# An AdaLN transformer block on one core: projections, attention tiles and bulk loads of the last batch put into other slots

## The chip, the cores and the metric

The kernel runs on one core of a Trainium2 chip. The metric is device time of one execution in microseconds; of several executions the median counts. PE is the matrix engine, DVE, ACT and POOL the vector, scalar and GpSimd engines, SP the engine that only issues transfers (DMAs) and waits. All data are float32.

## The reference

Four sequences of 512 tokens with 512 channels go through one block: a modulated layer norm, causal attention with 32 heads of 16 channels, a gated residual, a second modulated norm, and a linear layer with four active low-rank experts and a second gated residual.

```python
mod = (_silu(c) @ wmod).reshape(4, 6, 1, -1)
sa, ca, ga, sb, cb, gb = (mod[:, i] for i in range(6))
ga, gb = ((2 * (g >= 0) - 1) * max(abs(g), 0.25) for g in (ga, gb))
h = layernorm(x) * (1 + ca) + sa
q, k, v = (h @ W.T + b for W, b in ((Wq, bq), (Wk, bk), (Wv, bv)))       # 32 heads of 16
att = softmax(causal(q @ k.T / 4))
x = x + ga * ((att @ v) @ Wo.T + bo)
h = layernorm(x) * (1 + cb) + sb
y = h @ W_base.T + b_base + sum over 4 experts e of 2 * alpha[e] * (h @ A[e].T) @ B[e].T
alpha = softmax(log(prior + 1e-12) + h @ router_W.T + router_b)          # over the active experts
out = x + gb * y
```

## The kernel before

**Phase A, attention.** Work goes in 16 *units*: four batches, in each four units of eight heads (unit 0 to 3, `o` in the code; one unit needs the 128 columns of Q and K that hold its heads). A unit has 12 *slots* (`k` 0 to 11). In each slot PE makes, of the unit at hand, transposed scores (L429, `pe_score_part`) that ACT turns into exponentials (L657), and, of the **next** unit, score rows (L413, `pe_max_part`) of which DVE takes the row maxima (L703, the costliest work of DVE). POOL masks the diagonal blocks after every third slot (L822).

The maxima go into the scores by an extra contraction row. PE turns them after slots 1 and 7 (L452), ACT copies them to MT (L648), and SP writes them with two small transfers into QS (`QS<-MT`, L954, `sp_max_rows`). The pair that SP sends after slot 1 serves slots 6 to 11 of the same unit, that after slot 7 serves slots 0 to 5 of the next unit; in slots 0 and 6 PE waits for it (L423, semaphore s_mrow). PE multiplies exponentials and V in slots 1, 3, 7 and 9 (L469, 16 matmuls each time: one "PV group"), and turns the result (L480).

**Projections.** Two projections are computed as a *pair* in 24 *steps* which `pair_groups` spreads over slots, a Q and a K (L490) or two tiles of V (L494). When a Q/K pair has ended, the slot behind (`ended`) has it evicted by ACT (L609) and DVE (L739), and SP copies it in six Q and six K transfers of 128 KB to the rows that the matmuls read (L947, `sp_heads`; in code order `sp_slot` first calls `sp_max_rows` where a slot has it, then `sp_heads`). A unit's Q and K rows are due at slot 0 of the unit before it (L409, `wait_rows`). In units 0 and 1 the pair takes slots 10, 11, 12, 14 (12 and 14 are slots 0 and 2 of the next unit) and its transfers go out in slot 3.

**Singles** are pieces of PE work that sit in one slot each, at its end. In the last batch (`LAST`, flag `last`) they are "t", one of the attention *tiles*: four turns of attention output that came back from DRAM (L511), split by ACT (L642) and DVE (L748) for the output product; and "m", the modulation that is still due (L518, from wm_late). Projections, tiles and modulation share two PSUM banks and are counted by `fill_base` and `s_pjf`.

**POOL's bulk loads in the last batch:** attention output of a finished batch (`load_attention`, 1 MB), Wo (`load_late`, two transfers into raw_wo, which lies over the Q/K buffers QE and KE and so waits for the last Q/K rows), and wm_late (four transfers, twice). ACT and POOL split Wo into two parts (`act_late`, `pool_late`).

**Order of the work.** Every engine runs its own hand-written order of slots and does nothing out of order: an instruction that waits holds all behind it on its engine, SP's transfers too. The last batch begins at slot SPLIT of its unit 0. Unit 3 of the last batch has no next unit, so PE fills it with the output product (L1099). Phase B (from `pe_phase_b`) follows with the rest of the block.

In the last batch before, the slots hold:

```
unit 0: V pair 1 in 4, 5; V pair 2 in 6, 8; Q/K of unit 3 in 10, 11 and in 0, 2 of unit 1
unit 1: tiles 0 to 3 of batch 0 in 4, 5, 6, 8
unit 2: tiles of batch 1 in 5, 6, 10, 11; m2 in 7, m3 in 8
unit 3: m4 in 1, m5 in 2; output product
```

## Time and profile before

| | us |
|---|---|
| median of three executions | 565.98 |
| these executions | 563.87, 565.98, 569.62 |
| the profiled execution, its own time | 568.53 |
| its span (first to last instruction) | 566.8 |
| last batch, slot 0 of unit 1 to slot 0 of unit 2 | 365.83 to 388.49 |
| last batch, slot 0 of unit 2 to slot 0 of unit 3 | 388.49 to 416.93 |

Times in the profile count from the first instruction. PEclk is the clock that was granted to PE as a share of its full 2.4 GHz (on the page in tenths); 0.50 is the lower of its two levels, 1.2 GHz. A stretch that spans a change shows a mean. Where a row of the timeline ends in square brackets, the engine stood idle before it, for the time given, until the named work ended. "PEld" is the weight load that goes ahead of each matmul.

### The profile page before, as it was taken

To read this page: it belongs to the slowest core of one execution; us is meant where nothing else is said; L and a number is where in the kernel's file an instruction comes from. 1 tells how busy PE (TensorE), PEld (TensorE's weight loads), DVE (VectorE), ACT (ScalarE), POOL (GpSimd) and SP (SyncE) were. 2 spreads that over 40 slices of the span, in tenths; PEclk is the share of its full clock that TensorE was granted. 3 is DMA by queue.
4 is the path that set the end of the run, shared out by engine and by line. 5 is a ranking of instruction groups with operands and counts; after the bars stand their busy time and mean duration, and the time that the engine had idled before them with its cause. 6 is when DMAs were issued, how large, how long until landed. Compare 5 with 4: busy or idle time off the path is not lost.

```text
span 566.8 us, 12796 instructions
## 1 busy us (share of the span) xinstructions
PE 523.6 (92%) x4556; PEld 367.1 (65%) x4556; DVE 455.6 (80%) x1495; ACT 311.4 (55%) x611; POOL 199.9 (35%) x392
## 2 busy tenths in 40 slices
PE   2788899999999999999999999999999988999995
PEld 0477675666767567667666676754545676878884
DVE  4757889889987988998998888797664789789754
ACT  6601467667666766765767666575664362324140
POOL 2257134432322623232262322226445771322200
PEclk9978799999999999999999999997589998999999
DMA  8722454772763848548285594586675631406122
GB/s 274 267 91 95 74 61 63 145 111 56 102 84 52 113 123 108 74 62 114 51 107 74 66 120 70 81 153 153 240 258 115 199 111 45 138 5 157 11 75 75
DMA packets 46869, 61.96 MB, mean 109 GB/s; under 512 B 9012, under 2 KB 24692, under 8 KB 46806
## 3 DMA queue, kind: packets, MB, share of 16 engines
q1 hardware_dynamic: 42742, 49.34, 47.3%
q0 software_dynamic: 4064, 11.80, 6.0%
q8 instruction: 37, 0.61, 0.5%
q14 instruction: 26, 0.21, 0.2%
HBM read 26.91 MB, written 8.66 MB: 63 GB/s over the span
## 4 chain that ended last, share of the span: by engine, by line
PE 68%; DVE 9%; issue 4%; ACT 3%; POOL 2%; DMA 2%; SPq 1%; ACTq 0%; DVEq 0%
PE bank L490 13%; PE bank L469 12%; PE bank L1099 12%; PE bank L494 8%; PE bank L413 8%; PE bank L429 7%; PE bank L480 3%; DVE bank L703 2%; ACT PR L657 2%; DMA KS<-KE 1%; PE bank L1092 1%; PE bank L452 1%; SPq L947 1%; PE bank L1145 1%; POOL PR L822 1%
## 5 line engine op out<-in xcount | busy, mean ns | idle before, releaser
L703 DVE CUSTOM_DVE_ANT_0 bank<-bank,tri 128x512 f32<-128x512 f32 (+3 forms) x512 | 241.4, 511 | 43.6 <-PE bank L413 39.4
L657 ACT ACTIVATE PR<-bank 128x512 f32<-128x512 f32 (+1 forms) x384 | 192.0, 528 | 81.3 <-PE bank L429 77.7
L822 POOL TENSOR_SCALAR_AFFINE_SELECT PR<-PR 128x256 f32<-128x256 f32 x256 | 98.1, 419 | 244.9 <-ACT PR L657 244.9
L413 PE MATMUL bank<-KS,QS 48*128 48x512 f32 (+3 forms) x512 | 144.1, 345 | 7.2 <-DVE MB L703 3.5
L429 PE MATMUL bank<-QS,KS 50*128 50x512 f32 (+3 forms) x512 | 138.8, 356 | 2.2 <-ACT PR L657 2.0
L490 PE MATMUL bank<-HT,WQ 64*128 64x512 f32 (+1 forms) x372 | 110.9, 408 | 2.5 <-DVE HT L1610 2.3
L490 PE MATMUL bank<-HT,WK 64*128 64x512 f32 (+1 forms) x372 | 109.8, 406 | 0.0
L413 PEld LDWEIGHTS bank<-KS,QS 48*128 48x128 f32 x512 | 90.1, 195 | 27.8 <-issue 13.0
L429 PEld LDWEIGHTS bank<-QS,KS 50*128 50x128 f32 x512 | 82.9, 191 | 16.7 <-ACT PR L657 10.1
L469 PE MATMUL bank<-PR,V 128*17 128x512 f32 (+3 forms) x1024 | 85.3, 453 | 0.0
L490 PEld LDWEIGHTS bank<-HT,WQ 64*128 64x128 f32 (+1 forms) x372 | 63.2, 190 | 13.8 <-PE bank L490 4.1
L494 PE MATMUL bank<-WV,HT 64*128 64x256 f32 x768 | 64.2, 297 | 7.9 <-DVE KE L739 3.2
L703 DVE DVE_READ_ACCUMULATOR2_ANT MB<- 128x1 f32 x512 | 71.6, 140 | 0.0
L494 PEld LDWEIGHTS bank<-WV,HT 64*128 64x128 f32 x768 | 56.3, 196 | 13.8 <-issue 5.4
L490 PEld LDWEIGHTS bank<-HT,WK 64*128 64x128 f32 (+1 forms) x372 | 63.5, 191 | 2.2
L469 PEld LDWEIGHTS bank<-PR,V 128*17 128x17 f32 x1024 | 24.2, 99 | 51.5 <-issue 47.7
L1099 PE MATMUL bank<-WB,H 128*128 128x512 f32 x192 | 48.5, 403 | 0.0
L1099 PE MATMUL bank<-WO,AT 128*128 128x512 f32 x192 | 48.2, 399 | 0.0
L1099 PEld LDWEIGHTS bank<-WB,H 128*128 128x128 f32 x192 | 36.1, 193 | 7.5
L1099 PEld LDWEIGHTS bank<-WO,AT 128*128 128x128 f32 x192 | 34.9, 188 | 8.2 <-issue 0.9
L663 ACT ACTIVATE OE<-bank 128x512 f32<-128x512 f32 x32 | 19.1, 598 | 25.9 <-PE bank L480 20.1
L1419 POOL TENSOR_TENSOR X<-X,GBO 128x512 f32<-128x512 f32 x16 | 21.3, 1336 | 18.0 <-DMA X<-in_x 17.9
(139 smaller groups left out, 576.2 us busy)
## 6 DMA issues: line engine op xcount, KB each, us to landing
QS<-QE SPq DMA_DIRECT2D x84, 128.0 KB, 4.5
KS<-KE SPq DMA_DIRECT2D x84, 128.0 KB, 6.8
ao_dram<-AO SPq DMA_DIRECT2D x16, 256.0 KB, 3.5
AON<-ao_dram POOLq DMA_DIRECT2D x4, 1024.0 KB, 6.5
wm_late<-in_wmod POOLq DMA_DIRECT2D x8, 512.0 KB, 7.5
X<-in_x SPq DMA_DIRECT2D x16, 256.0 KB, 4.3
out<-T SPq DMA_DIRECT2D x16, 256.0 KB, 2.1
XH<-in_x SPq DMA_DIRECT2D x3, 1024.0 KB, 7.2
```

The costliest lines, as they stand in the source:

```text
L413: mm = nc.tensor.matmul(MX[ring_bank[entry]][:, off:off + n], QS[rows(h, 48), f, j, qb * 128:(qb + 1) * 128], KS[rows(h, 48), f, j, 0:n], ...
L429: mm = nc.tensor.matmul(ST[h][:, off:off + n], KS[rows(h, 50), f, j, i * 128:(i + 1) * 128], QS[rows(h, 50), f, j, 128 * i:L], start=True, ...
L469: mm = nc.tensor.matmul(PO[32 * h4:32 * h4 + VW, 128 * i:L], V[:, i, head, :], PR[:, gi, h4, BLK_OFF[i]:BLK_OFF[i] + L - 128 * i], start=( ...
L480: mm = nc.tensor.transpose(MX[ring_bank[entry]][:, qb * 128:(qb + 1) * 128], OE[:, qb * 128:(qb + 1) * 128], ident[:, :])
L490: return nc.tensor.matmul(dst[:, :], W[wi][tile, kt, arg * 128:(arg + 1) * 128], HT[hi][tile, kt, :], start=start, stop=stop)
L494: return nc.tensor.matmul(dst[:, 0:256], HT[hi][tile, kt, tt * 128:(tt + 1) * 128], WV[wi][tile, kt, vh * 256:(vh + 1) * 256], start=start ...
L657: nc.scalar.activation(PR[:, gi, 2 * h + jj, FILL_OFF[s]:FILL_OFF[s] + n], ST[h][:, 0:n], ACT.Exp, scale=HD ** -0.5).then_inc(s_ex[h], 1)
L663: nc.scalar.activation(OE[:, :], PO[:, :], ACT.Copy).then_inc(s_oe, 1)
L703: last = nc.vector.tensor_tensor_reduce(out=bank_[:, off:off + n], in0=bank_[:, off:off + n], in1=tri[:, L - n:L], scale=1.0, scalar=NEG, ...
L822: last = nc.gpsimd.affine_select(out=part, in_=part, compare_op=ALU.is_ge, fill=0.0, base=0, pattern=[[0, 2], [1, 128]], channel_multiplie ...
L1099: mm = nc.tensor.matmul(dst[:, :], act_parts[hi][:, kt, tt * 128:(tt + 1) * 128], w_parts[wi][:, kt, :], start=(kt == 0 and n == 0), stop= ...
L1419: nc.gpsimd.tensor_tensor(X1[:, n % 2, tt, :], X1[:, n % 2, tt, :], GBO[:, :], ALU.add).then_inc(s_xb, 1)
```

## The change

The flag `last` takes effect from slot 4 of the last batch's unit 0 instead of slot 8. From there:

```
unit 0: V pair 1 in 4, 5; Q/K of unit 3 in 6, 8, 10, 11
unit 1: V pair 2 in 4, 5, 6; tiles 0, 1, 2 of batch 0 in 8, 10, 11
unit 2: tile 3 of batch 0 in 0; m2 in 4, m3 in 6; tiles of batch 1 in 5, 8, 10, 11
unit 3: as before
```

POOL's loads of raw_wo and of the first half of wm_late move from slot 0 of unit 2 to slot 7 of unit 1, the second half of wm_late from slot 9 to 7 of unit 2, the third attention load from slot 10 to 6. The two parts of Wo are made in slot 11 of unit 1 and slots 0 to 2 of unit 2 (before: slots 3 to 6 for ACT and 4 to 7 for POOL). The first gate is made in slot 6 of unit 2 instead of 9, stored in 8 instead of 9 and read back in 9 instead of 11. The counts of the fills follow.

```diff
@@ -48,15 +48,17 @@
 COST = {"q": 12, "k": 12, "v": 12, "x": 4, "t": 4, "m": 16}
 PAIR_STEPS = 24
 ROOM = (9, 11, 6)
-SPLIT = 8
+SPLIT = 4
 RING = 3
 FIRST_HEADS = ((0, 1), (1, 2), (2, 4))
 FILLS_0 = 10
 FILLS_B = 20
-UNIT_FILLS = ((0, 6, 12, 16), (0, 6, 10, 16))
-LAST = {1: {4: ("t", (0, 0)), 5: ("t", (0, 1)), 6: ("t", (0, 2)), 8: ("t", (0, 3))},
-        2: {5: ("t", (1, 0)), 6: ("t", (1, 1)), 7: ("m", 2), 8: ("m", 3), 10: ("t", (1, 2)), 11: ("t", (1, 3))},
+UNIT_FILLS = ((0, 6, 12, 16), (0, 4, 9, 16))
+LAST = {1: {8: ("t", (0, 0)), 10: ("t", (0, 1)), 11: ("t", (0, 2))},
+        2: {0: ("t", (0, 3)), 4: ("m", 2), 5: ("t", (1, 0)), 6: ("m", 3), 8: ("t", (1, 1)), 10: ("t", (1, 2)),
+            11: ("t", (1, 3))},
         3: {1: ("m", 4), 2: ("m", 5)}}
+LAST_V = (1, 2, (4, 5, 6))
 
 
 def fill_base(o, last):
@@ -71,7 +73,7 @@
 
     for o, singles in LAST.items():
         if (kind, arg) in singles.values():
-            return fill_base(o, True) + FILLS_B * (B - 1) + list(singles.values()).index((kind, arg))
+            return fill_base(o, True) + FILLS_B * (B - 1) + 2 * (o == 1) + list(singles.values()).index((kind, arg))
 
 
 def unit_of(oo, arg):
@@ -103,20 +105,25 @@
                 ((("v", (0, 2)), ("v", (0, 3))), 4, spread([(4, 0), (5, 0), (6, 0)])),
                 ((("q", 2), ("k", 2)), 6, spread([(8, 0), (9, 0), (10, 0), (11, 0)]))]
     u = o % FT
-    if last and u:
+    if last and u > 1:
         return []
     groups = []
-    for n, (vh, tt, slots) in enumerate(V_PAIRS[u]):
+    for n, (vh, tt, slots) in enumerate((V_PAIRS[0][:1], (LAST_V,))[u] if last else V_PAIRS[u]):
         groups.append(((("v", (vh, tt)), ("v", (vh, tt + 1))), 2 * n, spread([(k, h) for k in slots for h in range(2)])))
+    if last:
+        return groups if u else groups + [((("q", FT - 1), ("k", FT - 1)), 2,
+                                           spread([(k, h) for k in (6, 8, 10, 11) for h in range(2)]))]
     f = (u + 3) % FT
     slots = (8, 10, 11, 12, 14) if u > 1 else (10, 11, 12, 14)
     groups.append(((("q", f), ("k", f)), 4 if u < 2 else 2, spread([(k, h) for k in slots for h in range(2)])))
     return groups
 
 
-def pair_number(kinds, o):
+def pair_number(kinds, o, last):
 
     kind, arg = kinds[0]
+    if last and 0 <= o < 2:
+        return (0, 2)[o] + 4 + (kind == "q")
     if o < 0:
         return 2 * arg - 1 if kind == "q" else arg[1]
     before = (0, 3, 4, 6)[o % FT] + 8 * (o // FT) + 4
@@ -145,7 +152,7 @@
     if o % FT == 1 and not last and o >= 0:
         return [("x", kt, offset) for kt, offset in X_SLOTS.get(k, ())]
     if last and o >= 1:
-        return [(*LAST[o][k], list(LAST[o]).index(k))] if k in LAST[o] else []
+        return [(*LAST[o][k], 2 * (o == 1) + list(LAST[o]).index(k))] if k in LAST[o] else []
     return []
 
 
@@ -462,7 +469,7 @@
                 pe.wait_ge(s_mask, at(b, 16, 2 * g + 2))
                 pe.wait_ge(s_oe, at(b, 8, g))
                 for n in range(2):
-                    pe.wait_ge(s_pjf[n], at(b, 10, 10 * bb + (FILLS_0 - 2) // 2 + (0 if f < 2 else 3)))
+                    pe.wait_ge(s_pjf[n], at(b, 10, 10 * bb + (FILLS_0 - 2) // 2 + (0 if f < 2 else 4 if b + bb == B - 1 else 3)))
             for i in blocks:
                 for h4 in range(4):
                     head = 8 * f + 4 * (h4 // 2) + 2 * gi + h4 % 2
@@ -528,7 +535,7 @@
                     pe.wait_ge(s_ald[arg[0]], 16)
                 pe_single(pe, b, kind, arg, fill_base(o, last) + offset)
 
-        def pe_pair_step(pe, b, kinds, oo, fill, n):
+        def pe_pair_step(pe, b, kinds, oo, fill, n, last=False):
 
 
             if n == 0:
@@ -537,7 +544,7 @@
                 if oo == -1:
                     pe.wait_ge(s_wlo, 3 if kinds[0][0] == "v" else 5)
             if n == PAIR_STEPS // 2:
-                pe.wait_ge(s_half, at(b, 16, 2 * pair_number(kinds, oo) + 2))
+                pe.wait_ge(s_half, at(b, 16, 2 * pair_number(kinds, oo, last) + 2))
             early, p = n < PAIR_STEPS // 2, n % (PAIR_STEPS // 2)
             if kinds[0] == ("q", 0) and early and p % 3 == 0:
                 pe.wait_ge(s_hl, at(b, 4, 4 * (oo // 4) + 5 + p // 3))
@@ -552,7 +559,7 @@
 
         def pe_steps(pe, b, o, k, half, last):
             for kinds, oo, fill, n in steps_at(o, k, half, last):
-                pe_pair_step(pe, b, kinds, oo, fill, n)
+                pe_pair_step(pe, b, kinds, oo, fill, n, last)
 
         def pe_visit(pe, b, o, k, final, first):
 
@@ -677,8 +684,8 @@
                 act_max_rows(act, b, 2 * o + 1)
             if k == 7 and not final:
                 act_max_rows(act, b, 2 * o + 2)
-            if last and o == 2 and 3 <= k < 3 + KT:
-                act_late(act, 0, k - 3)
+            if last and LATE.get((o, k)) is not None:
+                act_late(act, 0, LATE[o, k])
 
         def act_aux(act, b, kind, arg, fill, oo):
             if kind in "qk":
@@ -798,7 +805,7 @@
                     dve_aux(dve, b, kind, arg, fill, oo)
             if final and k in DVE_W:
                 dve_step(dve, ("W", 0, DVE_W.index(k)))
-            if last and (o, k) == (2, 9):
+            if last and (o, k) == (2, 6):
                 dve_gate(dve, 0)
             if final and k == 3:
                 dve_gate(dve, 1)
@@ -858,24 +865,24 @@
             for op, n, tt in norm_at(b, o, k - 1):
                 if op == "aggregate":
                     pool_rstd(pool, n, 0)
-            if last and o == 2 and 4 <= k < 4 + KT:
-                pool_late(pool, 0, k - 4)
+            if last and LATE.get((o, k)) is not None:
+                pool_late(pool, 0, LATE[o, k])
             if last and o in (1, 2) and k == 0:
                 for h in range(2):
                     pool.wait_ge(s_st_[h], 12 * (4 * b + o))
                 load_attention(pool, o - 1)
-            if last and (o, k) == (2, 0):
+            if last and (o, k) == (1, 7):
                 wait_rows(pool, b, 3)
                 for half in range(2):
                     load_late(pool, 0, half)
-            if last and (o, k) in ((2, 0), (2, 9)):
-                cols = 2 * (1 + k // 9) * D
-                if k:
+            if last and (o, k) in ((1, 7), (2, 7)):
+                cols = 2 * o * D
+                if o == 2:
                     pool.wait_ge(s_pj, late_fill("m", 3) + 1)
                 for kt in range(KT):
                     pool.dma_start(wm_late[:, kt, :], wmod[kt * 128:(kt + 1) * 128, cols:cols + 2 * D])\
                         .then_inc(s_wml[kt], 16)
-            if last and (o, k) == (2, 10):
+            if last and (o, k) == (2, 6):
                 pool.wait_ge(s_pj, late_fill("t", (0, KT - 1)) + 1)
                 load_attention(pool, 2)
 
@@ -986,9 +993,9 @@
                 sp_load_x(sp, b + o // FT, 2)
             if 4 * b + o in GATHER_UNITS and k == 8:
                 sp_gather_expert(sp, GATHER_UNITS.index(4 * b + o))
+            if last and (o, k) == (2, 8):
+                sp_store_gate(sp, 0)
             if last and (o, k) == (2, 9):
-                sp_store_gate(sp, 0)
-            if last and (o, k) == (2, 11):
                 sp.wait_ge(s_ll, KT)
                 sp_load_gate(sp, 0, 0)
                 sp_load_gate(sp, 0, 1)
@@ -1017,6 +1024,7 @@
                 slot(eng, B - 1, n // SLOTS, n % SLOTS, last=True)
 
 
+        LATE = {(1, 11): 0, (2, 0): 1, (2, 1): 2, (2, 2): 3}
         SLICES = [(WQ, 0, 128), (WK, 0, 128), (WV, 0, D), (WQ, 128, D), (WK, 128, D)]
         FIRST_V = (("v", (0, 0)), ("v", (0, 1)))
         raw_of = {id(W): r for W, r in zip((WQ, WK, WV), raw_w)}
```

## Rows read from the trace of the kernel before

**Rows 1.** The page: busy time of PE, and its clock in 40 slices

```profile
PE 523.6 (92%) x4556; PEld 367.1 (65%) x4556; DVE 455.6 (80%) x1495; ACT 311.4 (55%) x611; POOL 199.9 (35%) x392
...
PEclk9978799999999999999999999997589998999999
```

**Rows 2.** Stretches: unit 3 of one batch, units 0 and 2 of the last

```profile
core 0: us, PE busy (x) PEld busy (x) DVE busy (x) ACT busy (x) POOL busy (x), PEclk, DMA share, GB/s
...
322.90:345.36 22.46, 22.40 (x236) 15.16 (x236) 19.33 (x74) 15.31 (x32) 5.93 (x16) 1.00 0.66 87
345.36:370.47 25.11, 24.44 (x282) 17.42 (x282) 19.96 (x74) 15.96 (x34) 6.68 (x17) 1.00 0.58 83
...
394.38:422.15 27.77, 26.81 (x223) 14.21 (x225) 19.59 (x75) 17.98 (x38) 14.74 (x27) 0.68 0.71 252
```

**Rows 3.** Stretches of the last batch, same columns

```profile
374.20:380.00 5.80, 4.89 (x37) 3.25 (x36) 5.64 (x21) 5.43 (x11) 1.48 (x4) 1.00 0.93 132
...
386.00:388.50 2.50, 1.67 (x13) 0.93 (x9) 2.48 (x12) 2.11 (x5) 0.22 (x1) 0.98 0.74 141
388.50:396.00 7.50, 7.15 (x36) 3.81 (x37) 5.16 (x22) 3.28 (x7) 6.57 (x17) 0.50 0.41 144
396.00:408.90 12.90, 12.90 (x67) 6.84 (x69) 8.80 (x34) 8.98 (x17) 7.54 (x12) 0.50 0.81 287
...
419.10:422.50 3.40, 3.40 (x35) 1.16 (x37) 1.91 (x8) 1.35 (x3) 0.00 (x0) 0.50 0.97 339
```

**Rows 4.** Timeline of SP, last batch: start, us, line, transfer, count

```profile
373.41 3.78 SPq L947 DMA_DIRECT2D QS<-QE  x6
377.24 3.82 SPq L947 DMA_DIRECT2D KS<-KE  x6
...
420.42 1.18 SPq L1450 DMA_DIRECT2D GT<-gate_dram  x2
422.15 1.27 SPq L954 DMA_DIRECT2D QS<-MT  x2
```

**Rows 5.** Chain that ended last, in order of time: start, us, what

```profile
363.84 0.98 PE bank L490 x8
...
380.47 7.93 DMA KS<-KE
```

**Rows 6.** Timeline of PE: start, us, line, matmul, count, idle before and releaser

```profile
358.19 0.88 PE L494 MATMUL bank<-WV,HT 64*128 64x256 f32 x12
...
365.83 0.40 PE L413 MATMUL bank<-KS,QS 48*128 48x512 f32 x1
...
371.35 0.39 PE L490 MATMUL bank<-HT,WK 64*128 64x512 f32 x1
...
374.95 0.66 PE L511 MATMUL bank<-ident,AON 128*128 128x128 f32 x4
...
377.01 0.50 PE L413 MATMUL bank<-KS,QS 48*128 48x512 f32 x1
...
380.04 1.27 PE L469 MATMUL bank<-PR,V 128*17 128x512 f32 x16
...
388.49 0.76 PE L413 MATMUL bank<-KS,QS 48*128 48x512 f32 x1 [0.70 <-DMA KS<-KE]
...
391.38 2.33 PE L469 MATMUL bank<-PR,V 128*17 128x512 f32 x16
...
403.58 0.79 PE L413 MATMUL bank<-KS,QS 48*128 48x512 f32 x1
...
416.93 0.74 PE L429 MATMUL bank<-QS,KS 50*128 50x512 f32 x2
```

**Rows 7.** Timeline of the weight loads, slot 6 of unit 3, same columns

```profile
431.92 0.18 PEld L429 LDWEIGHTS bank<-QS,KS 50*128 50x128 f32 x2 [0.36 <-DMA QS<-MT]
```

**Rows 8.** Transfers in 40 slices of 367 to 374: POOL's attention load, alone

```profile
GB/s 0 0 0 0 0 0 0 0 0 0 0 164 164 0 0 70 140 94 140 351 515 421 398 398 374 421 421 421 515 421 301 252 173 23 0 0 0 0 0 0
```

**Rows 9.** The page's transfers: KB each, median us to landing

```profile
wm_late<-in_wmod POOLq DMA_DIRECT2D x8, 512.0 KB, 7.5
```

## The prediction

> **What bounds the kernel now.** I read the page first: PE is busy 92% of the span, and its clock line has digits well under 9 three quarters of the way through [rows 1]. So I cut the attention phase by unit, and then the last batch more finely. A unit at full clock takes 22.46 us, 25.11 where it holds two V pairs (unit 0); unit 2 of the last batch takes 27.77 at a mean clock of 0.68 [rows 2]. In the fine cut the reader sees the clock at 1.00 while three attention tiles are turned, at 0.98 in 386.0 to 388.5, then at 0.50 (1.2 GHz) from 388.5 to 408.9 and once more in 419.1 to 422.5 [rows 3]. Ahead of the first fall, slots 10 and 11 gave PE only scores and maxima while DVE was busy 2.48 of 2.50 us: PE waited. There the chain of waits runs through SP: the K rows of unit 3 landed 7.93 us after their last issue at 380.47, and PE waited 0.70 us for them [rows 4 to 6]. What bounds this stretch is thus DVE in unit 1 and the slow clock in unit 2.
>
> **The change, part by part.** Times are on the scale of the profiled execution.
>
> *Projection steps.* The second V pair leaves unit 0: 6 of its 24 steps (12 matmuls) take 0.88 us, so 3.5 us in all [rows 6]. The Q/K pair takes 0.98 us for 4 steps [rows 5], 5.9 us in all; half of it stood in slots 10 and 11 of unit 0, now all does (slots 6, 8, 10, 11): 2.9 us more. Unit 0 gets 0.6 us shorter, so slot 0 of unit 1 starts at 365.2 (before 365.83). From there to slot 6 it was 11.2 us (377.01). Off come the other half of Q/K (2.9) and two attention tiles (0.66 each), on come 15 of the 24 V steps (2.2): 9.2 us, so slot 6 is reached at 374.4 [rows 6].
>
> *The transfers behind the Q/K pair.* This step costs most. Until now the pair ended in slot 2 of unit 1: its last matmul starts at 371.35 and the first Q row is issued at 373.41, 2.1 us later; six Q and six K issues hold SP until 381.1, 7.6 us, and the last row lands at 388.4: 15.0 us from first issue to last landing [rows 4 to 6]. SP had sent the maxima of slot 1 (two small QS<-MT transfers, sp_max_rows) ahead of them. Now the pair ends in slot 11 of unit 0, so sp_slot issues the twelve transfers in slot 0 of unit 1, and the maxima of slot 1, which the scores of slot 6 wait for (L423), come after them on the same queue. First issue 365.2 + 1.9 = 367.1, rows landed by 382.1, maxima issued from 374.7 to 376.0. Does a small transfer wait for the large ones ahead of it? The trace has a case: maxima issued at 422.15 behind two gate loads reached PE only at 431.92, 9.8 us later, and PE had waited for them [rows 4, 7]. The bound below is thus the end of their issue, 376.0 (a wait of 1.6 us). The bound above is the rows' landing plus POOL's 1 MB load of attention rows, which is issued in slot 0 of unit 1 before as now, but so far ran ahead of the Q/K rows and now lies beside them: at the 400 GB/s or so that it reached alone, 2.6 us [rows 8], so 384.7. I take the middle of 0 and 2.6: 383.4. PE then stands 9.0 us in slot 6, with everything behind it in its order.
>
> The Trainium skill (DMA: Bandwidth & Descriptors, "Queues, rings and completion order") says that a DMA engine takes turns between the queues packet by packet. By it the load shares each engine with the rows all along, the maxima land at the upper end, 384.7, and the sum below would be 1.3 us more. No run here shows the two side by side yet.
>
> *After the wait.* Slots 6 to 11 of unit 1 took 11.5 us, the 0.70 us wait included [rows 6]. At full clock I put them at 10.3: that wait goes, DVE has one tile of three less to split there (about 0.5, an estimate), and V's last nine steps (1.3) lie under DVE's work. But after 9 us without work I expect the clock down; one PV group took 2.33 us at 0.50 where it took 1.27 [rows 6]. The V steps and PV of slot 7 follow at once, dense work, so I let it return within some 5 us and charge 2.0. Bounds: 0, and 4.2 for six slots at the 2.5 us a slot of the slow stretch (388.49 to 403.58) against 1.8. Unit 2 then starts at 395.7, 7.2 us later than before.
>
> *Unit 2.* It took 28.4 us from slot 0 to slot 0 (388.49 to 416.93), mostly at 0.50. Now slots 10 and 11 of unit 1 and slot 0 of unit 2 each carry a tile, as slots 4 to 6 of unit 1 did, where the clock stayed at 1.00 [rows 3]; m2, a tile and m3 follow in slots 4 to 6. So I forecast full clock. Below, DVE's own work in this unit is 19.59 us; above stands the fullest unit, 25.11 [rows 2]; I take twelve slots at the 1.8 us of unit 1's slots 6 to 11, which are of the same kind: 21.6. Gain 6.8 us.
>
> *Unit 3.* The second fall at 419.1 follows slots 10, 11 and 0 that carry the same tiles as before; I leave it in (0; at most 1.5 us back, of which 1.1 in one PV group).
>
> *Costed at nothing.* POOL's six loads (raw_wo, wm_late) now go out in slot 7 of unit 1, once the same Q/K rows have landed. Behind them on POOL waits the mask of slot 8, due in slot 1 of unit 2, some 8 us later. They land about 7.5 us after issue [rows 9], near 391, ahead of ACT's first WO part in slot 11 by about 3 us; without this cover ACT's exponentials slip by what is missing. The maxima of slot 7 share the engines with them and are due five slots on; without that, 1 or 2 us at slot 0 of unit 2. The WO parts (four each on ACT and POOL), the first gate and its store lie beside PE and DVE work of slots with room on those engines; the third attention load and the second wm_late load are due in unit 3 and later.
>
> **Sum.** +7.2 - 6.8 = +0.4 us, against an own time of 568.53 us (span 566.8 and 1.7 around it), which is 2.55 above the median of 565.98. On the median: 566.4 us. Its own bounds: landing 1.3 either way, return of the clock -2.0 to +2.2, unit 2 -2.0 to +3.5, second fall -1.5; as they won't all fall on one side, about 562.5 to 571.
>
> **Rivals.** (1) *The clock does not come back* after the long wait until m2 and m3 run, just as it stayed at 0.50 from 388.5 to 408.9 through two PV groups and more [rows 3]. Then slots 6 to 11 and 0 to 4, eleven slots, go at 2.5 instead of 1.8 us: 7.7 us, of which 2.0 are in the sum. Plus 5.7: 572.1 us. For it: that slow stretch held PV too. Against: it held no V steps. (2) *The clock falls again* at the start of unit 2, because tiles don't keep it up: four slots at 0.7 more, 2.8 us: 569.2. For it: before unit 3, two tiles in slots 10 and 11 did not prevent a fall. Against: three did in 374 to 380. The Trainium skill (TensorE: Matmul & The Clock Gate, "Part 4: PE-mode transpose") states that a transpose doesn't count as PE-busy in the same way; by that rule this rival holds, and the stretch 374 to 380 speaks against it. (3) *No wait to speak of*: the maxima overtake the rows and land within some 2 us of their issue. It decides if they land before about 378. Then the 9.0 us and the slow clock's 2.0 go, PE runs through, unit 2 starts at 384.7 and unit 3 at 406.3, 10.6 us early: 555.4 us; with a wait of 3 us 558.4. For it: the transfers are tiny. Against: the 9.8 us of [rows 7].
>
> **Chances.** Forecast 0.48, (1) 0.28, (2) 0.12, (3) 0.12. About 1% (5.7 us) is what a measurement of this kernel can tell from no change. Slower by over 1% (above 571.6): over half of (1), a little of the upper ends of the forecast and (2), 0.27. Faster by over 1% (below 560.3): nearly all of (3) and the forecast's lowest end, 0.15. Within: 0.58. The range leaves out the lower part of (3) and the uppermost of (1): 559 to 574.
>
> **What would show it.** Right: in unit 1 of the last batch SP's twelve QS/KS issues stand ahead of the QS<-MT pair; PE idles some 9 us at slot 6 until QS<-MT lands 15 to 18 us after the first Q row is issued; the clock falls to 0.50 there and is back before unit 2, which runs at 1.00 in about 22 us. Wrong: no such idle stretch, or one under 3 us (rival 3); 0.50 until m2 (rival 1); a second fall as unit 2 starts (rival 2). What would make it wrong altogether is a wait for the moved POOL loads in unit 1 or 2, which I costed at nothing.

## The result: 568.5 us, 0.6% above the kernel before

| | before | after |
|---|---|---|
| median, 20 executions each, on the same chip | 565.99 | 568.50 |
| the profiled execution, its own time | 568.53 | 566.35 |
| its span | 566.8 | 564.6 |

The ratio is 1.0063, with a 95% interval of 1.0043 to 1.0083: a small slowdown, but clear of no change. The profile of after happens to be faster than that of before, because its first 340 us, in which nothing was changed, took 4.8 us less (the maxima of slot 1 of unit 0 of the last batch are issued at 340.57 there, at 345.36 before). So I compare the two from this point on. From it to the maxima of slot 1 of unit 3 it was 76.8 us before and is 78.5 after.

The page of after, the two lines that answer to [rows 1]:

```profile
PE 514.5 (91%) x4556; PEld 362.1 (64%) x4556; DVE 453.2 (80%) x1495; ACT 311.1 (55%) x611; POOL 200.3 (35%) x392
PEclk9998799999999999999999999989989998999998
```

The queue first. SP's timeline (as [rows 4]), then the chain of waits and PE's timeline (as [rows 5, 6]) in unit 1 and 2 of the last batch; in after L961 is sp_max_rows, L954 sp_heads, L436 the scores, L420 the maxima, L518 a tile, L664 an exponential. "..." marks rows left out:

```profile
363.54 3.94 SPq L954 DMA_DIRECT2D QS<-QE  x6
367.52 3.84 SPq L954 DMA_DIRECT2D KS<-KE  x6
371.42 14.84 SPq L961 DMA_DIRECT2D QS<-MT  x4
```

```profile
372.10 6.93 DMA QS<-MT
```

```profile
361.24 0.39 PE L436 MATMUL bank<-QS,KS 50*128 50x512 f32 x1
...
363.24 0.44 PE L436 MATMUL bank<-QS,KS 50*128 50x384 f32 x1 [1.06 <-ACT PR L664]
...
372.30 0.39 PE L420 MATMUL bank<-KS,QS 48*128 48x512 f32 x1
...
379.07 0.79 PE L436 MATMUL bank<-QS,KS 50*128 50x512 f32 x1 [6.39 <-DMA QS<-MT]
...
402.36 0.66 PE L518 MATMUL bank<-ident,AON 128*128 128x128 f32 x4 [0.53 <-DMA AON<-ao_dram]
...
414.55 0.57 PE L436 MATMUL bank<-QS,KS 50*128 50x512 f32 x2 [1.06 <-DMA QS<-MT]
```

The rows show this: the pair of maxima (the first two of the x4) is issued right behind the last K row; it lands 6.93 us after its last issue, 15.5 us after the first Q row was issued, and PE has stood 6.39 us at slot 6 by then. Stretches of after, same columns as [rows 2]:

```profile
372.70:379.10 6.40, 0.03 (x2) 0.03 (x2) 1.12 (x4) 0.00 (x0) 1.18 (x4) 0.80 0.82 133
379.10:391.15 12.05, 12.04 (x98) 8.16 (x98) 7.85 (x32) 8.06 (x18) 5.07 (x10) 0.82 0.77 284
391.15:414.00 22.85, 20.75 (x223) 11.92 (x222) 21.57 (x84) 18.56 (x41) 15.44 (x31) 1.00 0.63 203
417.50:420.90 3.40, 3.40 (x47) 1.58 (x39) 0.00 (x0) 0.91 (x3) 0.00 (x0) 0.50 0.32 68
```

The clock falls in the wait (a mean of 0.80), comes back in slots 6 to 11 (0.82) and stays at 1.00 through unit 2, which stood at a mean of 0.64 before. Unit 2 takes 23.4 us (391.15 to 414.55), 28.4 before. The fall as unit 3 starts is there again [rows 3]. Counted from slot 1 of unit 0, unit 2 begins 50.6 us later in after and 43.1 before: the wait and what stands ahead of it cost 7.5 us, of which unit 2 gave back 5.0. What is left, 2.4 us, is about the difference of the medians (2.5).

### The profile page after: what moved, and what is told of

Read it like the earlier page. It is cut to its first block and busy times, and to the rows that moved or that the text cites. A ratio compares the mean times of both kernels' runs of the same rounds, so it can differ in the third digit from the quotient of the medians.

```text
span 564.6 us, 12796 instructions
## 1 busy us (share of the span) xinstructions
PE 514.5 (91%) x4556; PEld 362.1 (64%) x4556; DVE 453.2 (80%) x1495; ACT 311.1 (55%) x611; POOL 200.3 (35%) x392
## 5 line engine op out<-in xcount | busy, mean ns | idle before, releaser
L664 ACT ACTIVATE PR<-bank 128x512 f32<-128x512 f32 (+1 forms) x384 | 192.0, 528 | 87.1 <-PE bank L436 83.1
L436 PE MATMUL bank<-QS,KS 50*128 50x512 f32 (+3 forms) x512 | 136.4, 350 | 10.7 <-DMA QS<-MT 7.4
L420 PE MATMUL bank<-KS,QS 48*128 48x512 f32 (+3 forms) x512 | 140.8, 336 | 5.0 <-DVE MB L710 3.4
L497 PE MATMUL bank<-HT,WQ 64*128 64x512 f32 (+1 forms) x372 | 108.6, 400 | 3.0 <-DVE HT L1618 2.3
L497 PE MATMUL bank<-HT,WK 64*128 64x512 f32 (+1 forms) x372 | 107.7, 399 | 0.0
L420 PEld LDWEIGHTS bank<-KS,QS 48*128 48x128 f32 x512 | 87.2, 189 | 25.1 <-issue 10.3
L436 PEld LDWEIGHTS bank<-QS,KS 50*128 50x128 f32 x512 | 81.1, 188 | 25.5 <-ACT PR L664 10.6
L476 PE MATMUL bank<-PR,V 128*17 128x512 f32 (+3 forms) x1024 | 81.7, 437 | 0.0
L501 PE MATMUL bank<-WV,HT 64*128 64x256 f32 x768 | 66.0, 299 | 8.0 <-DVE KE L746 3.3
L497 PEld LDWEIGHTS bank<-HT,WQ 64*128 64x128 f32 (+1 forms) x372 | 61.6, 186 | 14.4 <-PE bank L497 3.8
L497 PEld LDWEIGHTS bank<-HT,WK 64*128 64x128 f32 (+1 forms) x372 | 61.9, 186 | 1.9
L1427 POOL TENSOR_TENSOR X<-X,GBO 128x512 f32<-128x512 f32 x16 | 21.6, 1356 | 17.2 <-DMA X<-in_x 17.0
```

The source lines that it names most:

```text
L420: mm = nc.tensor.matmul(MX[ring_bank[entry]][:, off:off + n], QS[rows(h, 48), f, j, qb * 128:(qb + 1) * 128], KS[rows(h, 48), f, j, 0:n], ...
L436: mm = nc.tensor.matmul(ST[h][:, off:off + n], KS[rows(h, 50), f, j, i * 128:(i + 1) * 128], QS[rows(h, 50), f, j, 128 * i:L], start=True, ...
L476: mm = nc.tensor.matmul(PO[32 * h4:32 * h4 + VW, 128 * i:L], V[:, i, head, :], PR[:, gi, h4, BLK_OFF[i]:BLK_OFF[i] + L - 128 * i], start=( ...
L497: return nc.tensor.matmul(dst[:, :], W[wi][tile, kt, arg * 128:(arg + 1) * 128], HT[hi][tile, kt, :], start=start, stop=stop)
L501: return nc.tensor.matmul(dst[:, 0:256], HT[hi][tile, kt, tt * 128:(tt + 1) * 128], WV[wi][tile, kt, vh * 256:(vh + 1) * 256], start=start ...
L664: nc.scalar.activation(PR[:, gi, 2 * h + jj, FILL_OFF[s]:FILL_OFF[s] + n], ST[h][:, 0:n], ACT.Exp, scale=HD ** -0.5).then_inc(s_ex[h], 1)
```

## The experiments

Each kernel was timed against the kernel before, on the same chip. The stretches are differences between the starts of SP's QS<-MT issues in the profiles, in us: u0 to u2 is from slot 1 of unit 0 to slot 1 of unit 2; u2 from its slot 1 to its slot 7; u2 to u3 from there to slot 1 of unit 3. Each is from one profiled execution, the ratio from several. Behind these columns, from slot 1 of unit 3 to the last instruction, it is 144.7 us before and 145.1 to 149.4 in the others (147.3 with Q/K back, 149.0 with Wo later, 145.4 with the loads spread): part of what a kernel gains in the columns is lost again behind them. Why this is so was not followed up. In the code, "..." and the comments at the ends of lines stand for what is left out.

| kernel | ratio to before, 95% interval | u0 to u2 | u2 | u2 to u3 |
|---|---|---|---|---|
| before | 1 | 49.0 | 15.4 | 12.4 |
| after | 1.0063 (1.0043 to 1.0083) | 55.3 | 11.3 | 11.9 |
| own queue | 1.0012 (0.9986 to 1.0039) | 50.4 | 11.0 | 12.8 |
| late work back | 1.0168 (1.0119 to 1.0217) | 54.5 | 15.3 | 12.1 |
| late work back, own queue | 1.0085 (1.0055 to 1.0116) | 50.3 | 15.9 | 12.4 |
| rows held | 1.0019 (0.9989 to 1.0050) | 51.8 | 12.3 | 12.7 |
| late work back, rows held, Wo later | 1.0023 (0.9992 to 1.0054) | 46.8 | 14.8 | 16.3 |
| Q/K back | 0.9993 (0.9963 to 1.0022) | 45.6 | 15.1 | 12.7 |
| Q/K back, Wo later | 1.0014 (0.9979 to 1.0049) | 45.7 | 14.6 | 14.6 |
| the same, tiles away | 1.0012 (0.9978 to 1.0047) | 47.9 | 12.9 | 14.6 |
| Q/K back, Wo later, wm_late early | 1.0070 (1.0043 to 1.0097) | 53.6 | 10.4 | 14.4 |
| Q/K back, loads spread | 0.9952 (0.9922 to 0.9981) | 45.6 | 13.7 | 12.5 |

**Own queue.** One edit to after:

```diff
-            if k == 1 and o >= 0:                                # SP
+            if k == 1 and o >= 0 and not (last and o == 1):
                 sp_max_rows(sp, b, 2 * o + 1)
...
                 act_max_rows(act, b, 2 * o + 1)                  # ACT, slot 1
+                if last and o == 1:
+                    sp_max_rows(act, b, 3)
```

> The changed kernel with one edit: the two QS<-MT transfers of slot 1 of unit 1 are issued by ACT on its own queue. Queue order: the wait at slot 6 goes. But then slot 11 of unit 1 comes at about 381, while raw_wo can only be loaded when the K rows have landed (about 379) and lands some 6 us later: ACT's first Wo part holds ACT's exponentials for 3 to 5 us, and PE behind them: about 563 us, 4 us more than with the late work back. If the rows' landing and not the order is what delays the maxima: as the change, 567 to 569.

The wait for QS<-MT at slot 6 is gone, so it was the order on SP's queue that made it. But in its place PE waits 2.01 us for ACT, which was held 2.15 us by the issue of the two transfers. ACT's and PE's timeline, and PE's clock behind it:

```profile
367.50 2.15 ACTq L963 DMA_DIRECT2D QS<-MT  x2
```

```profile
370.40 0.50 PE L436 MATMUL bank<-QS,KS 50*128 50x512 f32 x2 [2.01 <-ACT PR L664]
```

```profile
371.00:375.00 4.00, 4.00 (x29) 1.88 (x30) 1.25 (x4) 1.49 (x3) 0.97 (x3) 0.57 1.08 180
```

The clock fell all the same, and the time is 1.0012 of before where the expected 563 would be 0.995. The wait that I had expected, ACT's for raw_wo, did not come: ACT was at its first part of Wo only at 387.71, since slot 11 was later than I had put it.

**Late work back, and the same with its own queue.** After, with POOL's loads, the parts of Wo, m2, m3 and the first gate in their old slots; then with the edit above as well.

```diff
-        2: {0: ("t", (0, 3)), 4: ("m", 2), 5: ("t", (1, 0)), 6: ("m", 3), 8: ("t", (1, 1)), 10: ("t", (1, 2)),
+        2: {0: ("t", (0, 3)), 5: ("t", (1, 0)), 6: ("t", (1, 1)), 7: ("m", 2), 8: ("m", 3), 10: ("t", (1, 2)),
             11: ("t", (1, 3))},
...
-            if last and LATE.get((o, k)) is not None:           # ACT; POOL likewise, from slot 4
+            if last and o == 2 and 3 <= k < 3 + KT:
...
-            if last and (o, k) == (1, 7):                       # raw_wo
+            if last and (o, k) == (2, 0):
...
-            if last and (o, k) in ((1, 7), (2, 7)):             # wm_late
+            if last and (o, k) in ((2, 0), (2, 9)):
...
-            if last and (o, k) == (2, 6):                       # third attention load
+            if last and (o, k) == (2, 10):
...
```

> The changed kernel, with POOL's bulk loads, the parts of Wo, m2, m3 and the first gate back where they were before the change (loads of raw_wo and wm_late in slot 0 of unit 2 and slot 9, third attention load in slot 10, Wo parts in slots 3 to 7 of unit 2); Q/K of unit 3, the second V pair and the attention tiles stay where the change put them. My theory (the cost is the wait for the maxima at slot 6 of unit 1): that wait stays at 6 to 7 us, and only the small waits that the moved loads brought go (0.53 us in slot 5 of unit 2, 1.06 us at slot 0 of unit 3): about 567.0 us, against 568.5 for the change and 566.0 before. Rival, the moved POOL loads are the cost: the wait at slot 6 goes, about 560. Rival, the clock in unit 2 hung on m2 and m3 in slots 4 and 6 and not on the tiles: it falls to 0.50 in unit 2 until slot 7, about 571.

> As the kernel with the late work back, but the two small QS<-MT transfers of slot 1 of unit 1 (last batch) are issued by ACT on its own queue, right after it has made MT, and so not behind the twelve Q and K transfers on SP's queue. Theory queue order: they land within some 3 us of their issue at 366, long before slot 6 at 372; no wait there, the clock stays at 1.00 through unit 1, PE reaches slot 0 of unit 2 about 8 us earlier: about 559 us. Rival, the DMA engines are full with the rows and the attention load, whatever the queue: the maxima land 12 us or more after the first Q issue, the wait at slot 6 stays at 4 us or more, 565 to 567 us.

Both missed, in the same place. The wait at slot 6 stayed (5.09 us) in the first and went in the second, as expected (PE waits 1.75 us for ACT there instead). But the work that I moved back cost 1.0% (1.0168 against 1.0063) with the wait and 0.7% (1.0085 against 1.0012) without it. The late work back, PE's timeline (slot 6 of unit 1 and slot 5 of unit 2), ACT's (slot 3 of unit 2), and the clock ahead and behind:

```profile
379.13 0.79 PE L436 MATMUL bank<-QS,KS 50*128 50x512 f32 x1 [5.09 <-DMA QS<-MT]
...
403.79 0.38 PE L436 MATMUL bank<-QS,KS 50*128 50x256 f32 x1 [2.28 <-ACT PR L664]
```

```profile
402.14 0.63 ACT L644 ACTIVATE WO<-raw_wo 128x512 fp32r<-128x512 f32 x1 [2.84 <-DMA raw_wo<-in_WoT]
```

```profile
386.90:404.00 17.10, 13.51 (x115) 7.41 (x114) 14.96 (x56) 11.41 (x24) 10.25 (x24) 1.00 0.50 168
405.00:411.00 6.00, 6.00 (x35) 2.74 (x33) 4.56 (x16) 4.48 (x10) 5.18 (x7) 0.50 0.88 305
```

raw_wo is asked for at 395.55 and lands 6.6 us later; ACT, at full clock, comes to its first Wo part 2.84 us too early, PE runs dry behind ACT in slot 5, and the clock goes to 0.50 for some 7 us. In the kernel before slot 3 came later, because the clock was low already. So the place of the late work is no side matter of the change. Which part of it counts these two runs don't separate: loads, parts of Wo, gate, m2 and m3 moved together, and a clock at 0.50 up to m2 in slot 7 is also what the last rival named, that it hangs on m2 and m3 in slots 4 and 6. No run moved these two alone.

**Rows held.** After, with the twelve Q/K transfers sent behind the maxima, one slot on:

```diff
+            if last and (o, k) == (1, 1):
+                early = ended(1, 0, last)
+            held = last and (o, k) == (1, 0)
-            for ... in early + (ended(o, k, last) if 4 * b + o or k else []):
+            for ... in early + (ended(o, k, last) if (4 * b + o or k) and not held else []):
```

> The changed kernel with one edit: SP sends the twelve Q and K transfers of unit 3 in slot 1 of unit 1, behind the maxima of that slot, not in slot 0. Queue order: no wait at slot 6 (6.4 us and some 1.8 us of slow clock less). But the rows then land 3.9 us later, at slot 0 + 21 us, raw_wo some 6 us behind them, while the first part of Wo stands in slot 11 of unit 1, at slot 0 + 20: ACT waits there for 6 to 7 us, and PE behind it. So about 1.005 of the time before, as the change itself: the wait only moves. Rival (the moved loads have room to spare): 0.990.

As expected no wait at slot 6, and a new one of ACT in slot 11 (PE's behind it, in slot 1 of unit 2); it was half as long as I had put it, and the time 0.3% below the expected 1.005. ACT's and PE's timeline:

```profile
387.22 0.63 ACT L644 ACTIVATE WO<-raw_wo 128x512 fp32r<-128x512 f32 x1 [3.61 <-DMA raw_wo<-in_WoT]
```

```profile
388.97 0.69 PE L436 MATMUL bank<-QS,KS 50*128 50x384 f32 x1 [3.72 <-ACT PR L664]
```

**The attention load beside the rows.** After, with POOL's 1 MB load of slot 0 of unit 1 put into slot 7, behind the landed rows.

> The changed kernel with POOL's first attention load (1 MB, slot 0 of unit 1) issued only when the Q and K rows have landed (slot 7). It tells what the load beside them costs the rows and the maxima. By my forecast's lower end the load cost nothing and the maxima land 15.0 us after the first Q issue; in the changed kernel it was 15.5. By its upper end (the engines share their time, 2.6 us) they land 12.5 to 13 us after it. The tile of slot 8 then waits some 3 us for its rows, which is no part of the question.

This kernel ran once, so it has no line in the table. The maxima reached PE at 378.88, 14.95 us after the first Q issue at 363.93, against 15.5 with the load beside the rows. But the late work back, which has the load there too and is the same up to this point, took 14.3 (364.86 to 379.13). So one trace differs from another by over 1 us here, and what the load costs is too small to tell; the upper end, 2.6 us, did not show.

**Q/K back.** The late work back, and the Q/K pair in slots 10, 11, 0 and 2 again: what is left of the change is the V pair and the tiles.

```diff
-    spread([(k, h) for k in (6, 8, 10, 11) for h in range(2)])
+    spread([(k, h) for k in (10, 11, 12, 14) for h in range(2)])
```

> The changed kernel with the Q/K pair of unit 3 back in slots 10 and 11 of unit 0 and 0 and 2 of unit 1 (its transfers in slot 3, behind the maxima of slot 1), and the late work back as before; what is left of the change is the second V pair in unit 1 (slots 4 to 6) and the tiles in 8, 10, 11 and 0. If the tiles hold the clock in unit 2: no wait at slot 6, unit 0 is 3.5 us shorter, unit 2 takes 21 to 23 us at 1.00 (28.4 before), the V steps cost up to 3 us of unit 1: about 559 us. If the clock falls at the start of unit 2 as before, whatever stands in slots 10 and 11: unit 2 takes 27 us or more and the time is 564 to 566.

The maxima of slot 1 of unit 2 go out 3.4 us earlier than before, and still the time is the same (in the profile, 2.7 us are lost behind slot 1 of unit 3). That is the time of the second case, but the fall stands elsewhere: ACT waits 2.69 us for raw_wo in slot 3 of unit 2, PE 2.13 us behind it in slot 5, and the clock, 1.00 up to 393.8, is then at 0.50 until 400.6. PE's timeline and two stretches:

```profile
393.79 0.58 PE L436 MATMUL bank<-QS,KS 50*128 50x256 f32 x1 [2.13 <-ACT PR L664]
```

```profile
392.00:394.00 2.00, 0.21 (x1) 0.22 (x2) 1.15 (x7) 1.87 (x4) 1.16 (x1) 0.94 1.05 359
394.00:396.00 2.00, 2.00 (x9) 1.45 (x11) 1.05 (x4) 1.87 (x6) 0.75 (x3) 0.50 1.00 370
```

**Wo later; tiles away.** Q/K back with the Wo parts two slots later; then that with the first four tiles in slots 7, 8, 9 of unit 1 and 4 of unit 2.

```diff
-            if last and o == 2 and 3 <= k < 3 + KT:     # ACT; POOL 4
+            if last and o == 2 and 5 <= k < 5 + KT:     # ACT; POOL 6
```

```diff
-LAST = {1: {8: ("t", (0, 0)), 10: ("t", (0, 1)), 11: ("t", (0, 2))},  2: {0: ("t", (0, 3)), ...
+LAST = {1: {7: ("t", (0, 0)), 8: ("t", (0, 1)), 9: ("t", (0, 2))},  2: {4: ("t", (0, 3)), ...
```

> The kernel with Q/K back (second V pair in unit 1, tiles in 8, 10, 11, 0, late work as before the change), with one edit: the parts of Wo two slots later in unit 2 (ACT slots 5 to 8, POOL 6 to 9; before 3 to 6 and 4 to 7). In the kernel without the edit ACT stood 2.69 us in slot 3 of unit 2 for raw_wo, PE 2.13 us behind it, and the clock then fell to 0.50 for 7 us. Theory: this wait is what still brings the clock down in unit 2, and the place of the late work decides it. Without it unit 2 runs at 1.00 throughout and is 4 to 6 us shorter: 0.982 to 0.992 of the time before, some 558 us where before is 565. Rival: the clock falls in unit 2 for want of PE work in any case, 0.997 to 1.003 of the time before.

> As the kernel with Wo later, but the four tiles of batch 0 stand in slots 7, 8, 9 of unit 1 and 4 of unit 2 instead of 8, 10, 11 and 0; slots 10 and 11 of unit 1 and 0 to 3 of unit 2 then hold only scores, maxima and PV, as before the change. If the tiles there hold the clock: it falls at the start of unit 2 and unit 2 is 3 to 6 us longer than with the tiles in 10, 11 and 0; about 1.00 of the time before. If what brought the clock down there before was the 0.70 us wait for the K rows, and tiles have no part in it: within 1 us of the kernel with Wo later.

The wait for raw_wo went, and the time did not: my theory of one last wait fell. In the kernel with Wo later PE's next wait in line stood one slot on, in slot 6. Its chain, PE's timeline, DVE's timeline and two stretches:

```profile
387.65 7.57 DMA QS<-MT
```

```profile
395.27 0.87 PE L436 MATMUL bank<-QS,KS 50*128 50x512 f32 x2 [1.32 <-DMA QS<-MT]
...
408.94 0.38 PE L420 MATMUL bank<-KS,QS 48*128 48x256 f32 x1 [1.51 <-DVE AO L737]
```

```profile
405.40 0.84 DVE L1247 TENSOR_SCALAR G<-MOD 128x128 f32<-128x128 f32 x1
406.16 1.38 DVE L1248 SCALAR_TENSOR_TENSOR G<-MOD 128x128 f32<-128x128 f32 x1
```

```profile
388.00:394.00 6.00, 5.67 (x41) 3.03 (x41) 5.16 (x25) 4.06 (x9) 3.67 (x10) 1.00 1.00 387
394.00:400.00 6.00, 4.73 (x23) 2.56 (x27) 4.27 (x13) 3.74 (x7) 3.41 (x5) 0.51 1.02 360
```

The maxima of slot 1 of unit 2 go out on an idle queue of SP, while 4 MB that POOL has asked for are under way, and take 7.57 us. The Wo parts, now later on POOL, lie beside DVE's first gate, two operations of which take 0.84 and 1.38 us: that is the 1.51 us wait. With the tiles away the clock falls 11.0 us earlier, at 383.1 in slot 0 of unit 2, behind waits of 0.49 us (slot 11 of unit 1) and 0.62 us (slot 0), no longer than the 0.61 and 0.70 us at which it held with the tiles there. Tiles away, two stretches:

```profile
382.00:384.00 2.00, 1.68 (x7) 1.22 (x8) 1.87 (x9) 1.10 (x3) 1.76 (x7) 0.78 0.01 2
384.00:392.00 8.00, 7.77 (x44) 2.96 (x46) 4.73 (x20) 3.33 (x8) 6.13 (x13) 0.50 0.65 240
```

So tiles do hold the clock there. The expected 3 to 6 us did not show in the time, as both kernels have one such fall in this stretch, only at different places.

**wm_late early; rows held with Wo later.** To take 2 MB from beside those maxima, the kernel with Wo later with the first half of wm_late in slot 7 of unit 1; and after with the late work back, rows held and Wo later.

```diff
-            if last and (o, k) in ((2, 0), (2, 9)):
+            if last and (o, k) in ((1, 7), (2, 9)):
...
+                pool.wait_ge(s_pj, late_fill("t", (0, 0)) if o == 1 else late_fill("m", 3) + 1)
```

> As the kernel with Q/K back and Wo later, with one edit: the first half of wm_late (2 MB, POOL) is loaded from slot 7 of unit 1, once the second V pair has ended, and not in slot 0 of unit 2. In the kernel without the edit the maxima of slot 1 of unit 2, issued at 386.97 on SP's idle queue, landed only at 395.27 beside 4 MB that POOL had just asked for, PE waited 1.32 us at slot 6, and the clock was at 0.50 from 394 to 401. Theory: a bulk load on another queue delays the small transfer in proportion to what is pending; with 2 MB the maxima land by 393, no wait, the clock holds through unit 2: 4 to 5 us less, 0.990 to 0.995 of the time before. Rival: the 2 MB now slow the Q and K rows beside them (due at slot 0 of unit 2, 2 us to spare), a wait of 2 us or more stands there and the clock falls 10 us earlier instead: 1.00 of the time before, as without the edit.

> The changed kernel with the late work back (that ran at 1.017 of the time before), with the Q and K transfers of unit 3 held back from slot 0 to slot 1 of unit 1, so that SP sends the maxima first, and with the parts of Wo two slots later. Queue order: no wait at slot 6, the clock stays at 1.00 through unit 1; the rows are issued from slot 0 + 5.5 us on, land 15 us later, that is within a microsecond of slot 0 of unit 2; no wait for raw_wo. Some 6 us (slot 6), 2 us (slow clock behind it) and 5 us (raw_wo) less than the kernel with the late work back: 0.985 to 0.995 of the time before. If the rows then come too late for slot 0 of unit 2 by more than 2 us, the clock falls there and the time stays at 1.00 or above.

In the first the rival won, and by more than it said (1.0070 where it had 1.00): PE stands 5.99 us at slot 0 of unit 2 until the K rows are there, 20.4 us after the first Q issue (367.90), where it took 15.0 before. The load is issued in the middle of the rows (POOL's and PE's timeline; PE's releaser isn't named, but POOL waits for KS<-KE in the same stretch):

```profile
373.95 2.15 POOL L882 DMA_DIRECT2D wm_late<-in_wmod  x4 [0.43 <-PE bank L501]
...
388.77 1.43 POOL L1464 DMA_DIRECT2D raw_wo<-in_WoT  x2 [2.72 <-DMA KS<-KE]
```

```profile
388.30 0.76 PE L420 MATMUL bank<-KS,QS 48*128 48x512 f32 x1 [5.99 <-issue]
```

In the second unit 1 ran through at 1.00 without a wait at slot 6, 1.4% below the late work back. But the maxima of slot 1 of unit 2 came 1.84 us late there too, beside the same 4 MB, the clock fell, and the time is 1.0023 where 0.985 to 0.995 was expected.

**Loads spread.** Q/K back, with the first half of wm_late behind the mask of slot 2, and the Wo parts one slot on, clear of the gate:

```diff
-            if last and (o, k) in ((2, 0), (2, 9)):
+            if last and o == 2 and k in (3, 9):
...
-            if last and o == 2 and 3 <= k < 3 + KT:     # ACT
+            if last and o == 2 and 4 <= k < 4 + KT:
...
-                pool_late(pool, 0, k - 4)               # POOL, slots 4 to 7
+            for kt in {5: (0,), 6: (1,), 7: (2, 3)}.get(k, ()):
```

> The kernel with Q/K back (0.9993 of the time before), with the late work of unit 2 spread: the first half of wm_late is loaded in slot 3, behind POOL's mask of slot 2, and not in slot 0 (so only 2 MB lie beside the maxima of slot 1); ACT makes the parts of Wo in slots 4 to 7 (3 to 6), POOL in 5, 6, 7, 7 (4 to 7), so that nobody waits for raw_wo and POOL is through before DVE makes the first gate in slot 9 (with POOL's parts beside it, two of the gate's operations took 0.84 and 1.38 us where they take 0.22 and 0.29 alone). Theory: three waits in a row stood in this place, each of which alone brings the clock down: rows and DVE at slot 0, raw_wo at slot 3, maxima at slot 6. With none of them left the clock holds through unit 2 and it is 4 us shorter: 0.991 to 0.994 of the time before, which would beat both kernels. Rival: a fourth wait or the lack of PE work brings the clock down here too: 0.998 to 1.003.

This beats both kernels, 0.9952 of the time before, if by less than I had put it. No wait for raw_wo over 0.15 us, 0.43 us for the maxima at slot 6, the gate's two operations at 0.22 and 0.29 us. The clock still fell in unit 2, so the theory of three waits fell with it; but as unit 3 starts, where it was at 0.50 from 411 to 414 with Q/K back, it no longer does. PE's timeline and two stretches:

```profile
394.10 0.76 PE L436 MATMUL bank<-QS,KS 50*128 50x512 f32 x2 [0.43 <-DMA QS<-MT]
```

```profile
394.00:400.00 6.00, 5.90 (x36) 2.70 (x40) 4.58 (x16) 3.96 (x8) 4.83 (x7) 0.53 1.01 359
402.00:418.00 16.00, 15.26 (x199) 8.86 (x197) 11.25 (x43) 10.56 (x24) 7.55 (x18) 1.00 0.72 237
```

The fall in unit 2 hardly moved with the waits: it came at 393.8 with Q/K back, at 394.1 with Wo later and at 394.3 here, 11.8 to 12.3 us after slot 0 of the unit, at waits of 2.13, 1.32 and 0.43 us. So raw_wo and the maxima are not shown to be its cause. No kernel of this series, after included, ran units 1 and 2 without a fall.

## Why the prediction was right or wrong

The time came out 2.1 us above the forecast of 566.4 us, within the range. "No change" holds only to the 1% that the forecast set as its limit: 0.6% slower is clear of the noise. Nearly all of the 2.1 us is unit 2's (1.8).

*The queue (the step that costs most): right, the size smaller.* The maxima land behind the rows, 15.5 us after the first Q issue (forecast 16.3). The wait is 6.39 us, not 9.0, because PE came to slot 6 later than forecast: slots 0 to 5 took 11.06 us, not 9.2 (ACT and DVE evict Q and K in slot 0, PE waited 1.06 us), and unit 0 got 0.2 us longer, not 0.6 shorter (a wait of 0.61 us for ACT's V in slot 6). PE goes on 17.8 us after slot 0, forecast 18.2: the errors cancel, since the landing sets the restart. That the order on the queue makes the wait is shown by the own queue and by the held rows, which both take it away.

*POOL's load beside the rows (0 to 2.6 us, taken at 1.3): too small to tell.* The way from the first Q issue to PE's restart took 15.5 and 14.3 us with the load and 14.95 without. The engines' turns, packet by packet (the Trainium skill, DMA: Bandwidth & Descriptors, "Queues, rings and completion order"), would give 2.6 by the forecast's estimate. For this load, issued 0.7 us ahead of the first row, the traces don't agree. For 2 MB issued in the midst of the rows the trace does (wm_late early, one profile): 5.4 us more, 2.7 for each MB.

*After the wait (12.3 us, the clock back within some 5 us): right.* 12.08 us from 379.07 to 391.15, and rival (1) with it wrong.

*Unit 2 at full clock (21.6 us): the clock right, the time 1.8 short.* 23.4 us; of this 1.06 and 0.53 are waits that the moved POOL loads made (the maxima of slot 7 and the second attention load), which I had at nothing (with the late work back neither is there), and 0.70 a wait for DVE. Rival (2) is wrong for this kernel, and tiles away against tiles in 10, 11 and 0 shows that they hold the clock there: 0.50 from 384 to 392 without them, 1.00 with them. The Trainium skill (TensorE: Matmul & The Clock Gate, "Part 4: PE-mode transpose") states that a transpose in PE's transpose mode doesn't count as PE-busy in the same way. That stretch does not agree, if the tiles' turns are in that mode, which the trace doesn't tell. The tiles were tried at the start of unit 2 alone; m2 and m3, which the forecast named beside them for slots 4 to 6, were not tried alone.

*Costed at nothing: the step that failed.* The prediction put POOL's loads and the Wo parts beside other work at no price and gave the 6.8 us of unit 2 to the clock that the tiles and m2, m3 keep up. The late work back shows that the new place of this work, m2 and m3 with it, is worth 1.0% of the time (0.7% without the wait at slot 6). With it in the old place PE loses 2.28 us in slot 5 of unit 2 behind raw_wo's landing and the clock is at 0.50 for some 7 us; what I had read as cover in the kernel before was its slow clock. With the wait for raw_wo gone (Wo later) the clock fell all the same, so its share is open. As far as the gain of unit 2 comes from the moved loads and parts of Wo, and not from m2 and m3, it is in the sum under another name, and that the sum came out near is luck.

*The second fall stays: right*, for 3.4 us at 0.50.

What stays open: why the clock still falls at slot 6 of unit 2 with the loads spread, at a wait of 0.43 us, and not in after, where PE waited 0.70 and 0.53 us in the same unit. One candidate is m2 and m3: after and own queue have them in slots 4 and 6 and stay at 1.00, the kernels with the late work back have them in 7 and 8. Against it stands wm_late early, which has them in 7 and 8 too and stays at 1.00 from 394.3 on, through slot 11. The other is the wait ahead: in after and in wm_late early PE came out of a long wait with DVE ahead of it, so that the slots behind were dense. Neither was tried alone. Nor was it tried why the fall as unit 3 starts is gone with the loads spread.

## What to carry to other kernels

Before moving a producer earlier, write down what its queue sends next and who waits for that: twelve large transfers ahead of two small ones cost 6.4 us here. A wait removed from a stretch with several transfers under way uncovers the next: rows, raw_wo and maxima took turns, and only the kernel that eased them together got below before and after, by 0.5% of before. Where full clock is the gain, go through every wait that the slow clock has covered, and don't take the wait next to a fall for its cause until a run without that wait has moved the fall.

## What the runs showed of the hardware that was not expected

- Two small transfers with nothing ahead of them on SP's queue took 7.57 us beside 4 MB on POOL's queue (Wo later), 8.08 in another kernel (late work back, rows held, Wo later), and 6.66 beside 2 MB and 2 MB more asked for behind them (loads spread). Behind twelve transfers on their own queue they took about as long: 6.93 us in after, 5.54 in the late work back.
- Two DVE operations on 128x128 elements took 0.84 and 1.38 us while POOL made parts of Wo, 0.22 and 0.29 us with those parts elsewhere (loads spread). The Trainium skill (SBUF — State Buffer, "SBUF: two separate sides") tells of a port pair that an operation of POOL and one of DVE with two SBUF inputs hold in turn, the loser waiting; the second of them has two such inputs, and agrees. The first has one, and why it was slow is open.
- ACT was held 2.15 us by the issue of two transfers (own queue), 1.90 in the late work back with its own queue; SP's issue of the same two takes 1.3 us.
